# A semaphore for each image's product copies, and two convolutions in another order

**Profile.** The page is one execution under the profiler, slowest core; times in us unless marked ns, Lnnn a source line. Parts: engine busy times, 40 slices in busy tenths (PEclk is TensorE's granted clock), DMA queues, the critical chain, the costliest instruction groups (busy, mean ns, idle before and its releaser), DMA issues. The chain is left out here.

```text
span 550.8 us, 17976 instructions
## 1 busy us (share of the span) xinstructions
PE 495.4 (90%) x7888; PEld 370.5 (67%) x7888; DVE 343.8 (62%) x545; ACT 353.5 (64%) x658; POOL 27.5 (5%) x49
## 2 busy tenths in 40 slices
PE   3789999899999999999999999998889989989880
PEld 1279999899997766666756666567566666665560
DVE  4840002310027577767677666667869998999896
ACT  1233332333337888877887878868768778788666
POOL 0000000000000000000000000000010301203340
PEclk9999999999999999999999999999999999999995
DMA  8999987367000000000000000000000102112025
GB/s 338 415 420 386 334 317 302 143 228 316 1 1 4 4 3 2 2 4 1 4 2 2 4 2 2 2 3 4 1 4 2 62 20 77 42 40 79 26 91 190
DMA packets 12267, 53.45 MB, mean 97 GB/s; under 512 B 1176, under 2 KB 1432, under 8 KB 8096
## 3 DMA queue, kind: packets, MB, share of 16 engines
q1 hardware_dynamic: 12048, 52.19, 24.6%
q10 hardware_dynamic: 144, 0.13, 0.1%
HBM read 43.93 MB, written 8.39 MB: 95 GB/s over the span
## 5 line engine op out<-in xcount | busy, mean ns | idle before, releaser
L940 PEld LDWEIGHTS psum<-s_src,g_sb 128*64 128x64 f32 x2560 | 79.8, 138 | 31.8 <-issue 22.9
L1215 DVE TENSOR_TENSOR st<-arena 128x576 f32<-128x576 f32 x128 | 90.8, 751 | 0.8
L940 PE MATMUL psum<-s_src,g_sb 128*64 128x64 f32 x2560 | 88.7, 224 | 0.0
L917 PE MATMUL psum<-c2w,out 64*64 64x320 f32 x1024 | 85.1, 442 | 0.7 <-DVE arena L1296 0.7
L509 ACT ACTIVATE g_sb<-psum 128x640 f32<-128x640 f32 x128 | 83.3, 708 | 0.7 <-PE psum L917 0.6
L423 ACT ACTIVATE s_src<-psum,cst 128x128 f32<-128x128 f32 x128 | 36.4, 370 | 68.6 <-PE psum L778 68.5
L501 ACT ACTIVATE s_src<-psum 128x1152 f32<-128x1152 f32 x64 | 72.0, 1125 | 11.8 <-PE psum L896 11.8
L891 PEld LDWEIGHTS psum<-cst,st 128*128 128x128 f32 x512 | 55.0, 141 | 29.5 <-issue 23.3
L891 PE MATMUL psum<-cst,st 128*128 128x128 f32 x512 | 70.3, 280 | 3.6 <-issue 2.2
L778 PE MATMUL psum<-st,arena 128*128 128x128 f32 x512 | 60.5, 276 | 0.2 <-issue 0.2
L778 PEld LDWEIGHTS psum<-st,arena 128*128 128x128 f32 x512 | 59.4, 192 | 1.4 <-issue 0.5
(11 more groups left out here) (155 smaller groups left out, 614.8 us busy)
## 6 DMA issues: line engine op xcount, KB each, us to landing
arena<-in_w SPq DMA_DIRECT2D x32, 1024.0 KB, 7.7
x<-in_x SPq DMA_DIRECT2D x16, 512.0 KB, 10.3
out_y<-x SPq DMA_DIRECT2D x15, 512.0 KB, 3.1
c2w<-in_c2w SPq DMA_DIRECT2D x1, 640.0 KB
cst<-in_consts SPq DMA_DIRECT2D x1, 546.5 KB, 15.9
out_y<-x SPq DMA_DIRECT2D x2, 256.0 KB, 2.6
offw<-in_offw SPq DMA_DIRECT2D x2, 144.0 KB
c3w<-in_c3w SPq DMA_DIRECT2D x2, 128.0 KB
```

What stands on the lines that cost most here:

```text
L917: ins = mm(bank[(3, 6)[i] + h][tap * CB:(tap + 1) * CB, 0:GW], out1[r, c:c + PIX], c2w[r, l, tap, :], start=True, stop=True)
L940: ins = mm(bank[5][h * CB:(h + 1) * CB, c:c + PIX], g_sb[:, n % 2, i, h, j * CB:(j + 1) * CB], s_src[:, n % 2, chunk, i * PIX:(i + 1) * PI ...
L1215: dv.tensor_tensor(st[:, 2 * (n % 2) + h, :].rearrange("p (k a b) -> p k a b", k=TAPS, a=IMG_H), spread(hats[:, w % 4, h, q, 1], 3, full), ...
```

**Old kernel.**

| what | value |
|---|---|
| time, median of 3 (lowest to highest) | 551.44 us (550.7 to 552.12) |
| the profiled execution's own time, and its span | 552.86 us, 550.8 us |
| PE busy | 495.4 us (90%) |
| ACT busy | 353.5 us (64%) |
| DVE busy | 343.8 us (62%) |
| PE, DVE, ACT busy in 290 to 330 us (first layer) | 38.63, 28.62, 31.50 of 40 us |
| PE, DVE, ACT busy in 370 to 410 us (second layer, early) | 35.49, 28.86, 30.68 of 40 us |
| PE, DVE, ACT busy in 450 to 490 us (second layer, late) | 36.56, 37.29, 32.29 of 40 us |

**Reference program.**

```python
out = relu(norm(conv(x, conv1_w)))             # 256 -> 64 channels, first convolution
om = conv(out, off_w, pad=1, bias=off_b)       # offset convolution, 27 channels
off_x, off_y, m = om[:, 0:9], om[:, 9:18], om[:, 18:27]
out = deform_conv3x3(out, off_x, off_y, sigmoid(m), conv2_w)
out = relu(norm(out))
out = norm(conv(out, conv3_w))                 # 64 -> 256 channels, third convolution
return relu(out + x)
```

**Change tried.** The semaphore `g_ready`, which counted the copies of both pairs, becomes two, one for each pair. In the visits' steps 2 and 3, where a second-layer tile's `conv3` follows, ScalarE makes the copy of the second pair first. `conv3` and `conv1` then wait for the second pair's copy alone, `off_conv` for the first pair's. In step 1 `off_conv` is moved ahead of `conv3` (in step 1, `conv3` is only ever that of the first layer).

```diff
-        st_ready, t_done, s_ready, g_done, g_ready, f_done = (
-            sem(n) for n in ("st_ready", "t_done", "s_ready", "g_done", "g_ready", "f_done"))
+        st_ready, t_done, s_ready, g_done, f_done = (
+            sem(n) for n in ("st_ready", "t_done", "s_ready", "g_done", "f_done"))
+        g_ready = [sem(f"g{i}_ready") for i in range(2)]
...
-                act.activation(g_sb[:, n % 2, i], pair((3, 6)[i])[:, :, 0:GW], ACT.Copy).then_inc(g_ready, 1)
+                act.activation(g_sb[:, n % 2, i], pair((3, 6)[i])[:, :, 0:GW], ACT.Copy).then_inc(g_ready[i], 1)
...
                     evac_s(n + 1)
-                    evac_g(n + 1, 0)
-                    evac_g(n + 1, 1)
+
+                    for i in (1, 0) if u1 is not None and q >= 2 else (0, 1):
+                        evac_g(n + 1, i)
...
                     if n > 0:
-                        pe.wait_ge(g_ready, 2 * n - 1 + i)
+                        pe.wait_ge(g_ready[i], n)
...
                 pe.wait_ge(s_ready, n + 1)
-                pe.wait_ge(g_ready, 2 * n + 2)
+                for i in range(2):
+                    pe.wait_ge(g_ready[i], n + 1)
...
-            pe.wait_ge(g_ready, 1)
+            pe.wait_ge(g_ready[0], 1)
             off_conv(1)
...
                 sums(n)
-                if a1 is not None and q != 2 or u1 is not None and q >= 2 or q == 1:
-                    pe.wait_ge(g_ready, min(2 * n + 4, 2 * STEPS))
+
+                if q == 1 and v + 2 < len(VISITS):
+                    pe.wait_ge(g_ready[0], n + 2)
+                    off_conv(v + 2)
+                if a1 is not None and q != 2 or u1 is not None and q >= 2:
+                    pe.wait_ge(g_ready[1], min(n + 2, STEPS))
                 if q < 2 and a1 is not None:
                     conv3(LA, a1, q)
...
                     conv3(LB, u1, q - 2)
-                if q == 1 and v + 2 < len(VISITS):
-                    off_conv(v + 2)
```

**Forecast.** TensorE was taken to pace the kernel where the change acts, VectorE nearly as full in late visits; second-layer gains of 2.3, 1.5 and two at 0.1 make 4.0 us, none in the first: 547.4 us, 545.3 to 550.2 eight times in ten.

**Effect.** The kernel needs nearly the same time, 0.37% less.

The changed kernel takes 549.62 us (median of 14 runs, 548.71 to 551.37); the kernel before took 552.11 us in 14 runs of the same sessions. The ratio is 0.9963, with a 95% interval of 0.9953 to 0.9973: 0.37% faster, about 2 us of 552 (the two medians lie 2.49 us apart). The forecast was 4.0 us (547.4 against 551.44).

What follows compares the result with a forecast made beforehand.

Steps and rivals of the forecast that it cites:

- Step 1: Second layer, third and offset convolutions: one copy leaves each of 12 waits, at most 7.0 us off TensorE.
- Step 2: Second-layer visits: VectorE, nearly as full in the late ones, limits the gain to 2.3, 1.5 and two at 0.1: 4.0 us.
- Step 3: First layer: nothing expected; the third convolution ends about 2.1 us later, its residual moves about 0.4 us and still fits.
- The strongest way to slower: Margin missing: TensorE waits some 0.3 us in eight first-layer visits, VectorE swallows the second-layer gain; about 553.8 us; slower 0.07.
- the margin: First layer: residual ends near 315.5, the second half of the products starts near 315.8; it fits by 0.3 us.

Runs made afterwards that it cites:

- the new order alone: Against the kernel before: offset convolution first in step 1, copies in the old order, each convolution behind both copies; 555.07 us, ratio 1.0062.

**Why the prediction was right in direction and wrong in size.**

**The main cause.** The kernel went from 552.11 to 549.62 us, where 4.0 us of gain were forecast. The forecast gain of the second layer came in about the expected size, 4.15 us in the trace, and the first layer, where nothing was expected, gave 1.7 us of it back. There TensorE stopped inside the offset convolution of three visits (a visit is one tile of 16 images), without a wait, because its next instructions were not there: it took 2.81, 2.57 and 3.22 us in them, where 2.06 is usual. Shown by: stops in the offset convolution that lie a whole number of 256 instructions apart in the changed kernel and the variants counted; with 64 idle instructions put ahead of the changed kernel's program, the same work stopped in other visits and, in the one trace taken, had no lead left at the end of its steps; and the kernel before, with only such 64 instructions added, went from 552.02 to 555.85 us.

**Step 1: "at most 7.0 us comes off TensorE", in 12 waits for ScalarE's copies.** Right. The third convolution's 4.0 us of waits for the copies went to nothing, the offset convolution's 3.0 us to 0.3.

**Step 2: VectorE takes part of it, and 4.0 us are left.** Right in mechanism, and in size as far as the traces tell. The waits for VectorE grew from 6.9 to 10.1 us, and in the late visits its centring followed its additions without a gap. Visits 9 and 10, lightly loaded and so forecast at 1.17 us each, gave 1.14 and 1.01 (from the starts of the copies in step 1). In all the second layer gave 4.15 us in the trace, but stops for instructions changed there too: before, one of 1.69 us stood behind the offset convolution of visit 12; in the changed kernel the offset convolutions of visits 10 and 12 took 0.40 and 1.13 us more than the usual 2.06. The shorter waits by themselves are so worth about 4.0 us, an estimate from these two traces. With the two semaphores alone, the old order of copies and convolutions and no wait shorter, the second layer gave 0.93 us, most of it by the shorter stop in visit 12.

**Step 3: "In the first layer I expect nothing", because the two convolutions ran back to back and only change places.** This is the step that failed: instead of nothing, the first layer lost 1.7 us. The wait that it looked at stayed away as forecast: the third convolution's residual was done in time, and the products did not wait for it. What it left out is how fast the instructions are used. The sums are 40 products with their weight loads in 1.39 us, the offset convolution 144 with theirs in 2.06 us: 368 instructions in about 3.4 us, so that a piece of 256 that falls into them lasts some 1.8 to 2.6 us, an estimate (256 or 176 of the offset convolution's at 2.06/288 us each, the rest sums). In the changed kernel's trace a stop ended only 2.2 to 2.7 us after the instruction transfer ahead of it was booked, and that transfer was booked 0.2 to 1.5 us after the piece before it was begun. The third convolution is 4 long products in 1.13 us; standing between the two dense blocks it would give the supply that much more time. That fits what was seen: at nearly the same places in the stream, the visits near 202 and 312 us stopped with the new order and not with the old.

The order is not all of it. The 24 added wait instructions move the later pieces too: with the two semaphores alone the first layer lost 1.3 us, and with the third convolution put back ahead of the offset convolution the kernel took 549.69 us, no less than the changed one. How much the order costs is left open: it was 2.65 us on top of the two semaphores alone (555.07 against 552.42), and nothing measurable in the medians when the waits were shortened as well, though the first-layer instructions are the same (in the traces the first layer then lost 1.7 us with the new order and 0.76 with the old). The stops' lengths differ between runs at one and the same place (in visit 7, 0.94 us in the changed kernel's trace, 1.43 with the new order alone).

**The strongest way to slower** was that the residual behind the third convolution, now later, would hold up the second half of the next products. It did not occur; the margin, forecast at 0.3 us, was there (the residual ended at 316.14, that half began near 316.5). The danger was in the same visits but elsewhere.

**A hint that was there.** The trace before had two idle times of TensorE put down to "issue", both in the transposes (L891) right behind an offset convolution:

```profile
336.89 0.93 PE L891 MATMUL psum<-cst,st 128*128 128x128 f32 x7 [0.51 <-issue]
...
450.53 1.03 PE L891 MATMUL psum<-cst,st 128*128 128x128 f32 x8 [1.69 <-issue]
```

Both lie, to within two instructions, at places of the same kind, 36 x 256 + 194 and 53 x 256 + 194. 24 new instructions and an order that puts the two densest blocks side by side could change such stops and make others; the prediction read only waits with a releaser.

**What to carry to other kernels.**

A pacing engine that runs many short instructions can be short of instructions: look for idle time with "issue" as its reason behind the densest blocks, and try a long instruction between two such blocks: here it was worth 2.65 us in one comparison and nothing measurable in another. A change of some tenths of a per cent in a kernel like this is measured together with the shift that it causes in the instruction stream; to learn what the change itself is worth, shift the kernel before by some idle instructions and see how far its time moves. Take each step's start in both traces and subtract: it shows at once a gain in one stage that another gives back.

**What the runs showed of the hardware.**

The supply of instructions can be followed in the DMA view. This is the changed kernel, 445.5 to 446.5 us in 40 slices of 25 ns, with TensorE's stop in visit 12:

```profile
DMA  0000000000900000000000000000000000000000
...
DMA packets 1, 0.02 MB, mean 16 GB/s; under 512 B 0, under 2 KB 0, under 8 KB 0
```

```profile
445.28 1.94 PE L873 MATMUL psum<-out,offw 64*32 64x128 f32 x135
...
448.09 0.38 PE L873 MATMUL psum<-out,offw 64*32 64x98 f32 x9 [0.87 <-issue]
```

One 16 KB transfer is booked at 445.75, and 2.34 us later TensorE goes on. The piece before ran out after 135 products of the offset convolution (L873), at 447.22. The Trainium skill, "Runtime: NRT & Kernel Launch", section "Instruction fetch mechanics", says that the instruction memory is refilled in 16 KiB blocks of 256 instructions; the trace agrees (16.4 KB a transfer, stops a whole number of 256 instructions apart). The same section calls the cost of crossing such a boundary "mostly hidden", because instructions are issued more slowly than they are fetched. For most crossings that holds here, too; in the dense blocks it does not, with stops of 0.2 to 1.8 us, and there the measurement decides.

A stop can cost more than itself. In the kernel before with 64 idle instructions ahead of TensorE's program, one offset convolution stopped for 1.78 us, until 384.38; after that the granted clock of TensorE fell. The columns of the windows are: stretch, length, busy us of PE, PEld, DVE, ACT and POOL with instructions, granted clock, DMA share, GB/s.

```profile
380.00:384.40 4.40, 2.14 (x146) 1.82 (x142) 3.19 (x7) 2.81 (x4) 0.00 (x0) 1.00 0.02 4
...
386.00:389.00 3.00, 3.00 (x20) 1.42 (x20) 0.00 (x0) 1.92 (x3) 0.00 (x0) 0.52 0.02 5
389.00:391.00 2.00, 2.00 (x48) 1.55 (x44) 0.00 (x0) 0.70 (x1) 0.00 (x0) 1.00 0.00 0
```

The engine had been busy for 2.14 of 4.40 us; then for about 3 us it ran at 0.52, the lower of its two levels (1.2 of 2.4 GHz), and the products of that step took 2.28 us instead of 1.31. This visit lost 2.74 us in the step with the stop and 0.63 in the next.

An idle wait instruction is not free either. With 64 of them at the start of the changed kernel's TensorE program, each for a semaphore already set, the first matmul began at 12.17 us, and with 128 at 18.86: about 0.105 us each, an estimate from the two. Without them it began at 9.26, when its input had come.
